# Per-engine tail of a software-pipelined loop, expert choice entered in the gates, and the router's start moved

## What was changed

Each engine gets its own code for the end of the loop (end_pe, end_act, end_dve), and the loop stops at step 15; the order of the last products, copies, residuals and logits is set by hand, and the banks of the last item move (outbank, routebank). The choice of experts runs in four parts, the own tokens' at step 14; their mask no longer multiplies the hidden values on GpSimd: a second matmul adds -1e30 for experts that a token did not choose to its gate, and silu makes that zero. GpSimd makes the routed items' inverse deviations at the start of the next step instead of the end of its step. The gate matrix is made at step 4 and not at step 12, and ScalarE applies the own tokens' norm in step 12. The taps (weights of the later convolution) are made by VectorE in the third attention and not by GpSimd. The down projection interleaves its two tiles. Lines marked "..." are left out, among them widened buffers, bank names and semaphore names.

```diff
 ROUND = 1.5 * 2.0 ** 23
+NEVER = 1e30
...
         scorebank = [psS[0], psS[1], psQ]
-        hiddenbank = [psS[0], psS[1], psT[0], psT[1], psS[0]]
-        maskbank = [psK[:, 0:TOK], psK[:, TOK:2 * TOK], psT[1][:, 0:TOK], psT[1][:, TOK:2 * TOK]]
+        hiddenbank = [psS[0], psS[1], psK, psT[0], psO]
...
         def maps_pe(pe, banks):
...
             for k in banks:
-                if k == 3:
+                if k == 0:
+                    pe.wait_ge(c.hidden.sem, c.hidden.at(1))
+                elif k == 1:
+                    pe.wait_ge(d.biasT.sem, d.biasT.at(1))
+                elif k == 2:
+                    pe.wait_ge(c.hidden.sem, c.hidden.at(4))
+                else:
...
         def bias_transposes_pe(pe):
...
             pe.wait_ge(d.biasT.sem, d.biasT.at(1))
-            pe.wait_ge(t.res.sem, t.res.at(ITEMS))
+            pe.wait_ge(c.hidden.sem, c.hidden.at(3))
             for n in range(2):
-                nc.tensor.transpose(psV[:, n * P:(n + 1) * P], biasT[:, n, :], ident)
-            nc.tensor.matmul(psV[:, 2 * P:2 * P + H], ones[:], biasprod[:], start=True, stop=True).then_inc(d.bias_ps.sem, 1)
+                nc.tensor.transpose(psK[:, n * P:(n + 1) * P], biasT[:, n, :], ident)
+            nc.tensor.matmul(psK[:, 2 * P:2 * P + H], ones[:], biasprod[:], start=True, stop=True).then_inc(d.bias_ps.sem, 1)
...
                 pe.wait_ge(t.rowmax.sem, t.rowmax.at(2 * ITEMS))
-            elif k < 4:
+            elif k == 2:
+                pe.wait_ge(t.qk.sem, t.qk.at(2 * ITEMS))
+            elif k == 3:
                 pe.wait_ge(t.exp.sem, t.exp.at(2 * ITEMS))
             else:
-                pe.wait_ge(c.hidden.sem, c.hidden.at(1))
-            nc.tensor.matmul(hiddenbank[k][:, 0:TOK], w("C_wg")[:, k * P:(k + 1) * P], ownT[:], start=True, stop=True)
+                pe.wait_ge(t.heads.sem, t.heads.at(ITEMS))
+            nc.tensor.matmul(hiddenbank[k][:, 0:TOK], w("C_wg")[:, k * P:(k + 1) * P], ownT[:], start=True, stop=(k == FC - 1))
+            if k < FC - 1:
+                pe.wait_ge(c.selT.sem, c.selT.at(1))
+                nc.tensor.matmul(hiddenbank[k][:, 0:TOK], selmat[:, k * P:(k + 1) * P], selT[:], start=False, stop=True)
...
         def pe_choices(pe):
...
             pe.wait_ge(c.chosen.sem, c.chosen.at(5))
-            pe.wait_ge(t.heads.sem, t.heads.at(ITEMS))
+            pe.wait_ge(t.qk.sem, t.qk.at(2 * ITEMS))
             for a in range(2):
-                last = nc.tensor.transpose(psO[0:E8, a * P:(a + 1) * P], sel[:, a, :], ident)
+                last = nc.tensor.transpose(psK[0:E8, a * P:(a + 1) * P], sel[:, a, :], ident)
...
         def act_choices(act):
...
             act.wait_ge(c.selmat.sem, c.selmat.at(1))
-            nc.scalar.activation(selT[:], psO[0:E8, 0:TOK], ACT.Copy).then_inc(c.selT.sem, 1)
-        def pe_masks(pe):
-            pe.wait_ge(c.selT.sem, c.selT.at(1))
-            pe.wait_ge(c.hidden.sem, c.hidden.at(FC))
-            for k in range(4):
-                nc.tensor.matmul(maskbank[k], selmat[:, k * P:(k + 1) * P], selT[:], start=True, stop=True).then_inc(c.mask_ps.sem, 1)
-        def act_masks(act):
-            for k in range(2):
-                act.wait_ge(c.mask_ps.sem, c.mask_ps.at(2 * k + 2))
-                nc.scalar.activation(masks[:, 2 * k:2 * k + 2, :].rearrange("p k n -> p (k n)"), (psK, psT[1])[k][:, :],
-                                     ACT.Copy).then_inc(c.masks.sem, 1)
-        def pool_masked(pool):
-            for k in range(2):
-                pool.wait_ge(c.masks.sem, c.masks.at(k + 1))
-                pool.wait_ge(c.hidden.sem, c.hidden.at(4))
-                own = hidden[:, 2 * k:2 * k + 2, :]
-                nc.gpsimd.tensor_tensor(own, masks[:, 2 * k:2 * k + 2, :], own, ALU.mult).then_inc(c.masked.sem, 1)
+            nc.scalar.activation(selT[:], psK[0:E8, 0:TOK], ACT.Copy, bias=-1.0).then_inc(c.selT.sem, 1)
...
-            then(nc.vector.tensor_reduce(tally[:, 0:E8], sel[:].rearrange("p t e -> p e t"), AX.X, ALU.add))
             dve.wait_ge(c.sig.sem, c.sig.at(1))
-            then(nc.vector.tensor_tensor(key[:], sel[:], score[:], ALU.mult))
-            then(nc.vector.tensor_reduce(tok1[:], key[:], AX.X, ALU.add))
+            then(nc.vector.tensor_tensor(share, sel, score[:], ALU.mult))
+            then(nc.vector.tensor_reduce(tok1[:], share, AX.X, ALU.add))
             then(nc.vector.tensor_scalar(tok1[:], tok1[:], 1e-8, None, ALU.add))
             then(nc.vector.reciprocal(tok1[:], tok1[:]))
-            then(nc.vector.tensor_tensor(key[:], key[:], bc(tok1[:], 2, E8), ALU.mult))
-            nc.vector.tensor_reduce(tally[:, E8:2 * E8], key[:].rearrange("p t e -> p e t"), AX.X, ALU.add).then_inc(c.tally.sem, 1)
+            then(nc.vector.tensor_tensor(share, share, bc(tok1[:], 2, E8), ALU.mult))
+            nc.vector.tensor_reduce(tally[:].rearrange("p (c e) -> p c e", c=2), choice[:].rearrange("p c t e -> p c e t"), AX.X,
+                                    ALU.add).then_inc(c.tally.sem, 1)
...
         def pe_total(pe):
...
             pe.wait_ge(c.tally.sem, c.tally.at(1))
-            pe.wait_ge(c.selT.sem, c.selT.at(1))
-            nc.tensor.matmul(psO[:, 0:2 * E8], ones[:], tally[:], start=True, stop=True).then_inc(c.total_ps.sem, 1)
+            nc.tensor.matmul(psQ[:, 0:2 * E8], ones[:], tally[:], start=True, stop=True).then_inc(c.total_ps.sem, 1)
...
         def dve_mean(dve):
-            n = [6]
+            n = [5]
...
-        def pe_down(pe, a):
-            order = (4, 0, 1, 2, 3)
-            if a == 0:
-                pe.wait_ge(d.biases.sem, d.biases.at(2))
-            for k in order:
-                if a == 0 and k == 0:
-                    pe.wait_ge(c.masked.sem, c.masked.at(2))
-                if a == 0 and k < 4:
+        def pe_down(pe):
+            pe.wait_ge(c.hidden.sem, c.hidden.at(FC))
+            pe.wait_ge(c.logits.sem, c.logits.at(PAIRS))
+            for k in (4, 0, 1, 2, 3):
+                if k < 4:
                     pe.wait_ge(c.wd.sem, c.wd.at(k + 1))
-                last = nc.tensor.matmul(psV[:, a * D:(a + 1) * D], hidden[:, k, a * P:(a + 1) * P], w("C_wd")[:, k * D:(k + 1) * D],
-                                        start=(k == order[0]), stop=(k == order[-1]))
-            if a == 1:
-                last.then_inc(c.down_ps.sem, 1)
+                for a in range(2):
+                    last = nc.tensor.matmul(psV[:, a * D:(a + 1) * D], hidden[:, k, a * P:(a + 1) * P], w("C_wd")[:, k * D:(k + 1) * D],
+                                            start=(k == 4 and a == 0), stop=(k == 3 and a == 1))
+            last.then_inc(c.down_ps.sem, 1)
...
-        def taps_pool(pool):
-            pool.wait_ge(f.wstep.sem, f.wstep.at(5))
-            nc.gpsimd.tensor_tensor(taps[:], w("F_cw").rearrange("p (k f) -> p k f", k=3), bc(w("F_w1"), 1, 3), ALU.mult).then_inc(f.weights.sem, 1)
+        def taps_dve(dve):
+            nc.vector.tensor_tensor(taps[:], w("F_cw").rearrange("p (k f) -> p k f", k=3), bc(w("F_w1"), 1, 3), ALU.mult).then_inc(f.weights.sem, 1)
...
             dve_variance(dve)
+            taps_dve(dve)
...
         def experts_pe(pe):
-            pe_hidden(pe, 4)
             bias_maps_pe(pe, 0)
             bias_maps_pe(pe, 1)
-            pe_masks(pe)
-            maps_pe(pe, (0,))
+            maps_pe(pe, (0, 1))
             bias_transposes_pe(pe)
-            maps_pe(pe, (1,))
             pe_total(pe)
             maps_pe(pe, (2,))
-            pe_down(pe, 0)
-            pe_down(pe, 1)
+            pe_down(pe)
...
             bias_rows_act(act)
-            act_masks(act)
-            maps_act(act, (0,))
+            maps_act(act, (0, 1))
             bias_maps_act(act)
-            maps_act(act, (1, 2))
+            maps_act(act, (2,))
...
+        def outbank(k):
+            return psT[1][:, 0:TOK] if k == ITEMS - 1 else psV[:, TOK:2 * TOK]
+        def routebank(k):
+            return psV[:, 0:TOK + 2 * E8] if k == ITEMS - 1 else psQ[:, P:P + TOK + 2 * E8]
         def pipe_residual(dve, k):
...
                 wait(dve, t.out_ps, k - PAIRS + 1)
-                add = psV[:, TOK:2 * TOK].rearrange("p (t d) -> p t d", t=2)
+                add = outbank(k).rearrange("p (t d) -> p t d", t=2)
...
             for a in range(2):
-                last = nc.vector.scalar_tensor_tensor(out=logits[:, 2 * j + a, :], in0=psQ[:, 3 * P + a * E8:3 * P + (a + 1) * E8],
+                last = nc.vector.scalar_tensor_tensor(out=logits[:, 2 * j + a, :], in0=routebank(k)[:, TOK + a * E8:TOK + (a + 1) * E8],
...
         def gate_pe(pe):
...
             pe.wait_ge(loads["C"].sem, loads["C"].at(16))
-            wait(pe, c.logits, 1)
...
                 pipe_max_copy(dve, i - 1)
+            if i - 1 == GATE:
+                gate_dve(dve)
...
                 pipe_stats(dve, i + 3)
-            if i == ITEMS + 1:
-                dve_choose(dve, 0)
-            if routed(i - 4) and not ITEMS < i < ITEMS + 3:
```

(193 more changed lines are left out.)

2 lines of the change are left out of this document (removed).

## The computation

```python
x = x + self_attention(layernorm(x))                    # 16 heads of 8
x = x + cross_attention(layernorm(x), ctx)              # its output projection gives the router's input
h = layernorm(x)
scores = sigmoid(h @ gate_w.T + lb_bias)                # 8 experts
topw, topi = top_k(scores, 2)
topw = topw / (topw.sum(-1, keepdims=True) + 1e-8)
for e in range(8):
    m = topi == e
    wmean = (topw * m).sum() / maximum(m.sum(), 1)      # over all tokens
    y = (silu(h @ gw[e].T) * (h @ uw[e].T)) @ dw[e].T
    out += where(m.any(-1)[:, None], y * wmean, 0)
x = x + out + shared_mlp(h)
# then causal attention, cross attention with a temperature network, ternary conv FFN
```

## Where the time went without the edit

| | before |
|---|---|
| median of 3 runs | 247.57 us (245.9 to 250.26) |
| profiled execution, its time | 248.29 us |
| its span, slowest core (3) | 246.5 us |
| spans of the cores | 240.0 to 246.5 us |
| PE busy | 215.5 us, 87% |
| DVE, ACT, POOL busy | 149.4, 134.3, 117.0 us |
| granted TensorE clock, mean of core 3 | 0.934 |

### Profiler output for the unedited kernel

One profiled execution on the slowest core, in us unless ns is written; L12 is line 12 of the kernel. 1 busy time (PEld: TensorE's weight loads), 2 busy tenths in 40 slices (PEclk: granted clock), 3 DMA queues, 4 the chain that ended last, 5 costly groups with the idle time before them and its releaser, 6 DMA issues.

```text
span 246.5 us, 8577 instructions; the slowest of 8 cores (240.0 to 246.5 us)
## 1 busy us (share of the span) xinstructions
PE 215.5 (87%) x3620; PEld 164.1 (67%) x3620; DVE 149.4 (61%) x422; ACT 134.3 (54%) x271; POOL 117.0 (47%) x145
## 2 busy tenths in 40 slices
PE   7668789999999999799999999759799999788882
PEld 4435568788778788577887768549677766557431
DVE  4235625777778777644678665792757436853644
ACT  2454645788687777726454625435356517671141
POOL 5478865788788788542674111621551021420100
PEclk9797967999999999956999999977999999999998
DMA  6999900000000000000000000000000000000000
GB/s 137 302 327 340 318 36 4 3 5 3 3 3 5 4 3 7 3 0 3 3 3 4 3 3 3 0 0 3 3 4 0 3 0 3 0 3 0 3 0 21
DMA packets 1622, 9.63 MB, mean 39 GB/s; under 512 B 176, under 2 KB 560, under 8 KB 1072
## 3 DMA queue, kind: packets, MB, share of 16 engines
q1 hardware_dynamic: 1584, 9.08, 11.9%
HBM read 8.95 MB, written 0.13 MB: 37 GB/s over the span
## 4 chain that ended last, share of the span: by engine, by line
PE 65%; DVE 13%; issue 8%; ACT 6%; DMA 3%; POOL 3%; POOLq 0%; SPq 0%; DVEq 0%; ACTq 0%
PE psO L1715 13%; PE psS L1651 7%; PE psT L1668 6%; PE psK L1626 4%; PE psT L1661 3%; DMA x<-x_tiles 3%; PE psK L1627 3%; PE psV L1638 2%; PE psS L1038 2%; PE psV L1736 2%; PE psK L334 2%; DVE maxes L1467 2%; PE psS L591 2%; PE psK L1610 2%; PE psS L512 2%
## 5 line engine op out<-in xcount | busy, mean ns | idle before, releaser
L1467 DVE TENSOR_REDUCE maxes<-psS 128x16 f32<-128x1024 f32 x32 | 39.1, 1221 | 28.2 <-PE psS L1651 27.9
L1902 POOL TENSOR_TENSOR kx<-kT,w_A 128x1024 f32<-128x1024 f32 x16 | 30.3, 1893 | 16.0 <-ACT kT L1822 16.0
L1651 PE MATMUL psS<-kx,qT 32*64 32x256 f32 x512 | 37.4, 407 | 0.1
L1668 PE MATMUL psT<-qx,kT 32*64 32x256 f32 x512 | 35.4, 392 | 0.0
L1908 POOL TENSOR_TENSOR qx<-qT,w_A 128x1024 f32<-128x1024 f32 x16 | 30.5, 1905 | 0.0
L1830 ACT ACTIVATE shifted<-psT 128x1024 f32<-128x1024 f32 x16 | 16.4, 1023 | 17.8 <-PE psT L1668 17.8
L1715 PEld LDWEIGHTS psO<-vbd,probs 128*64 128x64 f32 x512 | 17.9, 148 | 8.9 <-issue 8.9
L1715 PE MATMUL psO<-vbd,probs 128*64 128x18 f32 x512 | 19.6, 220 | 2.5 <-issue 2.5
L1830 ACT ACTIVATE probs<-psT 128x1024 f32<-128x1024 f32 x16 | 16.4, 1024 | 9.2 <-PE psT L1668 9.1
L1455 POOL TENSOR_TENSOR routerstd<-routevar,minus_half 128x2 f32<-128x2 f32 x7 | 5.0, 710 | 33.7 <-ACT routevar L1385 18.4
L1651 PEld LDWEIGHTS psS<-kx,qT 32*64 32x64 f32 x512 | 19.7, 139 | 1.6 <-issue 1.3
(11 more groups left out here) (323 smaller groups left out, 474.8 us busy)
## 6 DMA issues: line engine op xcount, KB each, us to landing
w_D<-weights_D SPq DMA_DIRECT2D x1, 2608.0 KB, 27.0
w_F<-weights_F SPq DMA_DIRECT2D x1, 1536.0 KB, 12.5
w_C<-weights_C SPq DMA_DIRECT2D x1, 1256.0 KB, 19.2
context<-ctx_T SPq DMA_DIRECT2D x1, 1024.0 KB, 15.5
x<-x_tiles SPq DMA_DIRECT2D x1, 896.0 KB, 7.4
w_E<-weights_E SPq DMA_DIRECT2D x1, 637.5 KB, 27.9
w_A<-weights_A SPq DMA_DIRECT2D x1, 330.0 KB, 4.6
w_B<-weights_B SPq DMA_DIRECT2D x1, 321.5 KB, 13.0
```

The costliest lines, as they stand in the source:

```text
L1467: nc.vector.tensor_reduce(maxes[:, k % 2, 2 * half:2 * half + 2, 0:2 * HG], psSS[:, :].rearrange("p (g r m) -> p g r m", g=2, m=S), AX.X, ...
L1651: last = nc.tensor.matmul(psS[g % 2][o:o + 64, n * 256:n * 256 + 256], qT4[rows_of(g), k % 4, batch(b)], kx2[rows_of(g), k % 2, :, batch(b ...
L1668: last = nc.tensor.matmul(psT[g % 2][64 * e:64 * e + 64, n * 256:n * 256 + 256], kT4[rows_of(g), k % 4, batch(2 * e + n)], qx2[rows_of(g), ...
L1902: nc.gpsimd.tensor_tensor(kx2[:, k % 2, :, :], bc(kT4[:, k % 4, :], 1, HG), bc(w("headmask"), 2, TOK), ALU.mult).then_inc(t.kx.sem, 1)
```

## Timing with the edit

Run time went up by 6.9%.

| | before | after |
|---|---|---|
| median | 247.61 us (4 runs, 245.9 to 250.26) | 262.35 us (4 runs, 261.5 to 263.33) |
| ratio after / before | | 1.0688, 95% interval 1.0621 to 1.0755 |
| profiled execution, its time | 248.29 us | 263.33 us |
| its span, slowest core | 246.5 us | 261.5 us (core 5) |
| spans of the cores | 240.0 to 246.5 us | 254.2 to 261.5 us |

The changed kernel is 6.9% slower, far outside the predicted range. Medians are of all executions, while ratios leave out those in which some cores ran disturbed at a lower clock, as they do now and then with any kernel.

What follows compares the result with a forecast made beforehand. TensorE was taken as busy throughout except at step 12 and the loop's end. Gains of 5.5 us at the end and 3 us at step 12, together 8.5, gave 239.0 us, range 234.5 to 244.5.

Steps and rivals of the forecast that it cites:

- the rest of the loop: Loop steps other than 12, before its end: TensorE busy throughout, its work unchanged, so no gain or loss expected.
- a new stall in every step: Whole loop: what a slower kernel would need; no row suggested it; chance of slower 0.04.
- The delay of VectorE by GpSimd: End of the loop: first comparison takes 1.85 us beside GpSimd's taps; moving the taps gives about 1.7 us.
- The strongest way to the slower side: Loop's end: TensorE's fixed order makes it wait, clock falls on every core; total gain about 2 us, 245.5 us.
- The end of the loop: From step 15's end up to the expert stage's residual: 5.5 us gained in all.
- The last comparison: End of the loop: 1.85 us beside the taps, moving them gives 1.7 us; four tiles, not six, about 0.6.
- the mask products: End of the loop: masks by matmul, copy and GpSimd product vanish; with the tally's slowing by that product, about 1.5 us.
- the tally: End of the loop: slowed by GpSimd's mask product; counted with the vanishing masks as about 1.5 us gained.
- The taps on VectorE: Moved into VectorE's later wait for the temperature network: should cost nothing.
- Step 12: Where the router starts: stall and low clock cost about 7 us; 3 us gained, between 1 and 6.
- the doubt: Step 12: the own chain of copy, router and exponent stays inside the step, and the clock may fall anyway.

## Review

### Why the prediction was wrong

**The main cause.** The change puts the own tokens' choice of experts, five short VectorE operations, at VectorE's end of step 14 of the loop, in front of the copy of row maxima for which TensorE waits in step 15. TensorE idles 2.4 us there on every core of the profiled execution; around the end of that wait its granted clock falls from 1.00 (2.4 GHz) to 0.50 (1.2 GHz) and stays there about 38 us, through the loop's end (41 on one core). With nothing else changed, filling the idle time with unused matmuls took the kernel from 262.35 to 245.60 us, and moving the choice to step 12 to 244.83; putting the choice at step 14 into the kernel before took that from 247.48 to 263.76. Both directions give the same 16 to 18 us, of which the wait itself is 2.3.

**The step that failed** is what the prediction said of the rest of the loop: that nothing was expected from its steps other than 12, and that a slower kernel would need "a new stall in every step". One stall in one step was enough. The diff showed the choice entering step 14; it was counted only by what it takes off the end. TensorE was 97% busy in that part (19.47 of the 20 us from 120 us on core 3 of the kernel before), so the question to ask was how far VectorE can be late before TensorE notices. In the kernel with the choice at step 12, the copy starts at 132.92 us on the slowest core and TensorE reaches the place that needs it at 133.59: with 0.22 us for the copy itself, VectorE had about half a microsecond to spare, and the five operations take 1.3 us alone and 2.9 when GpSimd holds the first.

**The delay of VectorE by GpSimd was known and not applied.** The prediction used exactly this effect as a gain, at the end of the loop: a comparison of 48 columns took 1.85 us beside GpSimd's taps and 0.19 for 80 columns alone. At step 14 the same operation, for 16 columns, starts 0.36 us after GpSimd's query product (2.08 us) and takes 1.75 us, against 0.16 at step 12 in the kernel with the choice there. The Trainium skill, SBUF — State Buffer, section "SBUF: two separate sides", says that VectorE in its two-port mode and GpSimd take one pair of ports as a lock for a whole instruction; the trace agrees, the comparison ending within 0.03 us of the product. By subtraction the hold is 1.6 of the 2.4 us. That it is also what tips the clock is not shown cleanly: with a VectorE delay that made TensorE wait 0.63 us, the profiled execution kept the clock, at 245.74 us, but in three others one or two cores each had a mean clock of 0.87 to 0.88 and set a longer time.

**The price of a low clock at the loop's end was too small.** The strongest way to the slower side was named, a fall of the clock at the loop's end on every core, and priced so that 245.5 us remained; how long such a fall lasts was not asked. In the kernel before a low stretch lasts about 7 us at the loop's end (seven of the eight cores) and 7 to 10 at step 12 (all eight); in the changed kernel it lasts about 38. From VectorE's copy of the last item's row maxima to the addition of the expert stage's result to x, the changed kernel takes 42.7 us with the clock low, and the same code 28.3 with it high. The length is not fixed either: with the choice added to the kernel before it was about 34 us on seven cores and 14 on the eighth. The clock came back 1.6 to 4.5 us after 32 dense matmuls, added at the end of step 15, began, and the kernel then took 252.43 us with its wait unmended. The Trainium skill, TensorE: Matmul & The Clock Gate, section "What's actually happening", puts it as "the default state is throttled, and activity releases the throttle"; that run agrees. In the changed kernel, though, the clock stayed at 0.50 for about 38 us with TensorE 99% busy by the profile. What in the loop's end keeps the clock low was not tried and stays open.

**The end of the loop** was forecast at 5.5 us gained. With the choice moved to step 12, the stretch from the last copy of maxima to the expert stage's result goes from 31.4 us (mean of the cores) to 28.3: 3.1 us. On the one core of the kernel before whose clock stayed high there it goes from 31.0, so the clock is little of it. The sum was read from core 3, where the stretch took 33.5 us and the gain would be 5.2; on the seven others it took 31.0 to 31.2. The last comparison does fall from 1.85 to 0.18 us, and the mask products are gone, but the hidden products and the tally still stand in one VectorE queue behind the last logits, and TensorE still waits 1.15 us for the tally. The taps on VectorE cost nothing visible: they take 1.75 us of a wait for the temperature network, of which 0.5 us is left behind them.

**Step 12** was forecast at 3 us (1 to 6), with the clock falling anyway as the doubt. The doubt held for five of the changed kernel's eight cores. The stretch around step 12, from VectorE's copy of item 10's row maxima to that of item 13's, took 31.8 us before; where the clock now stays up it takes 27.0, and where it falls 30.1 to 31.8. So nearly the whole gain is the clock that stays up: a core that fell for about 7 us took 30.5 us before and takes 30.1 to 30.4 after. With the choice at step 12 three of eight cores fell; their spans are 238.0 to 242.5 us and those of the others 234.1 to 237.1, and the time is that of the slowest, so the 4.8 us hardly reach it. With that, and an end of the loop that gains 3 us and not 5.5, the kernel with the choice at step 12 is at 244.83 us (1.1% faster, interval 0.7 to 1.6%) and not at 239.

### What to carry to other kernels

Where TensorE runs without gaps, price every instruction added to another engine by its slack: how much later can the result come on which TensorE waits next? A gap of 2.4 us cost 17 us here, because the clock fell and the work behind it did not bring it back; unused matmuls in the gap, or a place two steps earlier, removed the loss. And on eight cores a gain that five cores get and three do not hardly shows, as the slowest core sets the time.

### What the runs showed of the hardware that was not expected

- A granted clock of 0.50 lasted about 38 us while the profile counted TensorE as 99% busy; 32 dense bf16 matmuls of 256 columns ended it 1.6 to 4.5 us after they began.
- Around a wait of 2.4 us the clock fell on all 24 cores profiled (the changed kernel, the kernel before with the choice at step 14, and the changed kernel with dense matmuls added behind the fall), and around one of 1.75 to 1.82 us (four sums on VectorE in the choice's place) on 8 of 8. It seems not to be certain: in the changed kernel's three other executions one core each had a span of 237.5 to 246.3 us at a mean clock of 0.93 to 0.96, and in two others with the four sums some cores had 235 to 243 us at 0.93 to 0.98.
- VectorE's comparison with a constant (fp32, SBUF to SBUF) waits for a GpSimd product that has begun: 1.75 us for 16 columns, against 0.16 alone. Its sum over 512 columns beside the same product is not held: 0.68 us, as alone.
